# A mixture-of-experts and LoRA kernel: the first loads cut in halves on two queues, the first pairs of products reordered

### What is the reference?

```python
# x: 128 x 32 x 128 float32, router_logits (cond_8): 128 x 8
def _gemma_mlp(x, gate_w, up_w, down_w):          # H = 128, I = 512
    g = jnp.einsum('bsh,hi->bsi', x, gate_w)
    u = jnp.einsum('bsh,hi->bsi', x, up_w)
    return jnp.einsum('bsi,ih->bsh', jax.nn.gelu(g, approximate=True) * u, down_w)

rw = jax.nn.softmax(router_logits, axis=-1)
w, sel = jax.lax.top_k(rw, 2)
w = w / w.sum(axis=-1, keepdims=True)
dense_w = zeros((B, 8)).at[arange(B)[:, None], sel].add(w)
out = sum over 8 experts e of dense_w[:, e] * _gemma_mlp(x, skill_e)
out = out + _gemma_mlp(x, shared_gate, shared_up, shared_down)
x = x + out
# LoRA: R = 16, scale 2, mixed over 8 experts by the logits w = cond_8
out = jnp.einsum('btc,oc->bto', x, W_base) + b_base
h = jnp.einsum('btc,erc->bter', x, As)
lora = jnp.einsum('bter,eor,be->bto', h, Bs, w)
x = x + out + lora * 2.0
```

### What does the change do?

The first x tile is loaded in two halves, one issued by SyncE, one by ScalarE's queue; chunk 0 of the shared weights is loaded as its first 256 columns (the blocks of pair 0) and the rest; chunk 1 goes ahead of the constants. The tile of ones is 128 columns wide instead of 512, and it is multiplied six times instead of seven. The first U becomes a plain product. The third pair is written to the banks OB and D[0] instead of G[0] and U[0], so it waits for no Gelu or multiplication. On ScalarE the exponential of the logits goes ahead of both splits, and the split of chunk 1 ahead of the Gelu table; on VectorE the routing's steps up to the index of the largest go ahead of the low parts.

```diff
-WARM = 7
+WARM = 6
...
+        def g_bank(q):
+            return OB if q == 2 else G[q % 2]
+        def u_bank(q):
+            return D[0] if q == 2 else U[q % 2]
...
             sp.dma_start(logits[:], cond).then_inc(cond_in, 16)
+            sp.dma_start(acc[:, halves_of[0]], xT[:, halves_of[0]]).then_inc(x0_in, 16)
...
-            sp.dma_start(acc[:, 0:N], xT[:, 0:N]).then_inc(x0_in, 16)
+            load_shared(1)
             sp.dma_start(const_sb[:, 0:C_EARLY], const[:, 0:C_EARLY]).then_inc(const_in, 16)
-            load_shared(1)
             load_shared(2)
...
-            def plain_unit(v, after_step=()):
...
+            def first_unit():
+
+                raw, x = acc[:, 0:N], (x_hl[:, 0, 0:N], x_hl[:, 1, 0:N])
+                gate, up = ([slice((2 * j + k) * P, (2 * j + k + 1) * P) for j in range(NB)] for k in range(2))
+                pe.wait_ge(first_in, 16)
+                pe.wait_ge(x0_in, 32)
+                pe.matmul(G[0][:], sh_raw[:, gate[0]], raw, start=True, stop=True).then_inc(gate_done, 1)
+                pe.matmul(U[0][:], sh_raw[:, up[0]], raw, start=True, stop=True).then_inc(up_done, 1)
+
+                pe.wait_ge(sh_hi_done, 1)
+                pe.wait_ge(x_hi_done, 1)
+                pe.matmul(G[1][:], sh_hi[:, gate[1]], x[0], start=True, stop=False)
+                pe.wait_ge(x0_lo_done, 1)
+                pe.matmul(G[1][:], sh_hi[:, gate[1]], x[1], start=False, stop=False)
+                pe.wait_ge(sh_lo_done[0], 1)
+                pe.matmul(G[1][:], sh_lo[:, gate[1]], x[0], start=False, stop=True).then_inc(gate_done, 1)
+                product(U[1][:], (sh_hi[:, up[1]], sh_lo[:, up[1]]), x, True, True).then_inc(up_done, 1)
+
+                pe.wait_ge(sh_hi_done, 2)
+                for bank, c in ((g_bank(2), gate[2]), (u_bank(2), up[2])):
+                    pe.matmul(bank[:], sh_hi[:, c], x[0], start=True, stop=False)
+                    pe.matmul(bank[:], sh_hi[:, c], x[1], start=False, stop=False)
+                count_products()
+                pe.wait_ge(sh_lo_done[1], 1)
+                pe.matmul(g_bank(2)[:], sh_lo[:, gate[2]], x[0], start=False, stop=True).then_inc(gate_done, 1)
+                pe.matmul(u_bank(2)[:], sh_lo[:, up[2]], x[0], start=False, stop=True).then_inc(up_done, 1)
+                plain_down(0)
+
+                pe.wait_ge(gelu_done, 2)
+                product(G[1][:], (sh_hi[:, gate[3]], sh_lo[:, gate[3]]), x, True, True).then_inc(gate_done, 1)
+                pe.wait_ge(mul_done, 2)
+                product(U[1][:], (sh_hi[:, up[3]], sh_lo[:, up[3]]), x, True, True).then_inc(up_done, 1)
+                plain_down(1)
...
-            act.dma_start(sh_raw[:, 0:CH], shared_w[:, 0:CH]).then_inc(shared_in[0], 16)
+            act.dma_start(sh_raw[:, 0:2 * P], shared_w[:, 0:2 * P]).then_inc(first_in, 16)
+            act.dma_start(acc[:, halves_of[1]], xT[:, halves_of[1]]).then_inc(x0_in, 16)
+            act.dma_start(sh_raw[:, 2 * P:CH], shared_w[:, 2 * P:CH]).then_inc(shared_in[0], 16)
...
-            split_shared(0)
             act.wait_ge(negmax_ready, 1)
             act.activation(expd[:], logits[:], ACT.Exp, bias=negmax[:, 1:2], scale=1.0,
                            accum_out=expsum[:, 0:1]).then_inc(exp_done, 1)
             split_x(0)
+            split_shared(0)
+            split_shared(1)
             act.activation(unused[:, 1:2], g[3][:, 0:1], ACT.Gelu_apprx_tanh)
...
             early_gelu(0)
-            split_shared(1)
             early_gelu(1)
             split_x(1)
+            early_gelu(2)
             split_x(2)
-            early_gelu(2)
             split_shared(2)
...
-            dve.memset(g[3][:], 1.0).then_inc(warm_ready, 1)
+            dve.memset(g[3][:, 0:P], 1.0).then_inc(warm_ready, 1)
...
-            split_shared(0)
             dve.wait_ge(exp_done, 1)
             seen(step(dve.reciprocal(expsum[:, 1:2], expsum[:, 0:1])))
             seen(step(dve.tensor_scalar(probs[:], expd[:], expsum[:, 1:2], None, ALU.mult)))
-            split_x(0, x0_lo_done)
             seen(step(dve.max(top[:], probs[:])))
             found = step(dve.max_index(top_i[:], top[:], probs[:]))
+            split_x(0, x0_lo_done)
+            split_shared(0)
```

More of the change, by code:

```diff
@@ L232, in moe_lora_kernel @@
         dve_step = sem("dve_step")
+        first_in = sem("first_in")
         warm_ready, pos_ready = sem("warm_ready"), sem("pos_ready")
@@ L539, in table_products @@
                 last.then_inc(tables_done, 1)
-            plain_unit(0, [(1, count_products)])
+            first_unit()
             pe.wait_ge(x_hi_done, 2)
@@ L596, in split_x @@
             def split_x(t):
-                act.wait_ge(x0_in if t == 0 else x_in[t - 1], 16)
+                act.wait_ge(x0_in if t == 0 else x_in[t - 1], 32 if t == 0 else 16)
                 act.activation(x_hl[:, 0, t * N:(t + 1) * N], acc[:, t * N:(t + 1) * N], ACT.Copy
@@ L603, in split_shared @@
             def split_shared(k):
+                if k == 0:
+                    act.wait_ge(first_in, 16)
                 act.wait_ge(shared_in[k], 16)
@@ L694, in early_gelu @@
                 act.wait_ge(gate_done, q + 1)
-                act.activation(g[q % NB][:], G[q % 2][:], ACT.Gelu_apprx_tanh).then_inc(gelu_done, 1)
+                act.activation(g[q % NB][:], g_bank(q)[:], ACT.Gelu_apprx_tanh).then_inc(gelu_done, 1)
             early_gelu(0)
-            split_shared(1)
             early_gelu(1)
             split_x(1)
+            early_gelu(2)
             split_x(2)
-            early_gelu(2)
             split_shared(2)
@@ L1032, in plain_multiply @@
                 dve.wait_ge(up_done, q + 1)
-                dve.tensor_tensor(g[q % NB][:], g[q % NB][:], U[q % 2][:], ALU.mult).then_inc(mul_done, 1)
+                dve.tensor_tensor(g[q % NB][:], g[q % NB][:], u_bank(q)[:], ALU.mult).then_inc(mul_done, 1)
             normal_weights()
```

### What does the profiler show before the change?

How to read it: one execution, slowest core, us unless ns; L and a number is a source line. 1 busy time by engine, 2 the same in 40 slices (tenths; PEclk the granted TensorE clock), 3 DMA queues, 4 the chain that set the end, 5 groups by cost and what they waited for, 6 DMA issues and landing times.

```text
span 255.2 us, 5243 instructions
## 1 busy us (share of the span) xinstructions
PE 250.6 (98%) x1215; PEld 207.7 (81%) x1215; DVE 226.1 (89%) x403; ACT 179.6 (70%) x332; POOL 152.8 (60%) x461
## 2 busy tenths in 40 slices
PE   7999999999999999999999999999999999999995
PEld 6767898989898989898888888888888878888874
DVE  4789789998989998989999999999986898989892
ACT  6864877777777777777777787776856556666652
POOL 0796793948585949490864356534200999999000
PEclk9999999999999999999999999999999999999999
DMA  7805233343333333333333113330000001111112
GB/s 201 315 3 206 83 126 125 126 123 126 123 123 123 123 123 123 123 125 124 126 123 123 41 82 123 123 113 11 1 5 0 0 0 42 44 41 42 41 44 82
DMA packets 7186, 23.95 MB, mean 94 GB/s; under 512 B 1152, under 2 KB 1920, under 8 KB 7168
## 3 DMA queue, kind: packets, MB, share of 16 engines
q1 hardware_dynamic: 7024, 23.50, 26.9%
q10 hardware_dynamic: 144, 0.26, 0.3%
HBM read 21.66 MB, written 2.10 MB: 93 GB/s over the span
## 4 chain that ended last, share of the span: by engine, by line
PE 92%; DVE 4%; issue 1%; ACT 1%; DVEq 0%; ACTq 0%
PE D L365 9%; PE U L365 9%; PE G L366 9%; PE G L365 9%; PE U L366 9%; PE U L367 9%; PE G L367 9%; PE D L366 9%; PE D L367 9%; PE D L399 1%; PE OB L510 1%; PE OB L365 1%; PE OB L367 1%; PE OB L366 1%; DVE a_lo L943 1%
## 5 line engine op out<-in xcount | busy, mean ns | idle before, releaser
L1215 POOL CAST xg<-x_hl 128x64 fp32r x249 | 69.6, 330 | 32.9 <-issue 32.8
L642 ACT ACTIVATE g<-G 128x512 f32<-128x512 f32 (+1 forms) x94 | 55.6, 592 | 44.4 <-DVE a_lo L943 22.4
L957 DVE TENSOR_TENSOR g<-g,U 128x512 f32<-128x512 f32 (+1 forms) x94 | 63.5, 676 | 14.2 <-PE U L367 7.5
L943 DVE TENSOR_TENSOR a_lo<-g,a_hi 128x512 fp32r<-128x512 f32 (+1 forms) x97 | 68.6, 708 | 0.0
L629 ACT ACTIVATE a_hi<-g 128x512 fp32r<-128x512 f32 (+1 forms) x97 | 59.7, 616 | 0.7 <-DVE g L1111 0.7
L1265 POOL TENSOR_TENSOR w_raw<-y 128x32 f32 x128 | 39.1, 344 | 17.1 <-DVE y L971 17.1
L937 DVE TENSOR_TENSOR w_lo<-w_raw,w_hi 128x512 fp32r<-128x512 f32 x62 | 43.9, 709 | 0.3 <-ACT w_hi L623 0.3
L623 ACT ACTIVATE w_hi<-w_raw 128x512 fp32r<-128x512 f32 x69 | 43.0, 623 | 0.0
L365 PE MATMUL D<-a_hi,w_hi 128*128 128x512 f32 (+2 forms) x92 | 33.4, 364 | 0.2 <-DVE a_lo L943 0.2
L366 PE MATMUL D<-a_lo,w_hi 128*128 128x512 f32 (+2 forms) x92 | 32.5, 354 | 0.0
L367 PE MATMUL D<-a_hi,w_lo 128*128 128x512 f32 (+2 forms) x92 | 32.4, 353 | 0.0
(11 more groups left out here) (205 smaller groups left out, 504.0 us busy)
## 6 DMA issues: line engine op xcount, KB each, us to landing
w_raw<-skill_w SPq DMA_DIRECT2D x23, 768.0 KB, 4.3
acc<-xT SPq DMA_DIRECT2D x8, 256.0 KB, 6.3
out_dram<-w_raw SPq DMA_DIRECT2D x7, 256.0 KB, 2.0
y<-shared_w SPq DMA_DIRECT2D x2, 256.0 KB, 5.0
y<-shared_w ACTq DMA_DIRECT2D x1, 256.0 KB, 2.7
cond_er<-condT SPq DMA_DIRECT2D x16, 4.0 KB
out_dram<-w_raw SPq DMA_DIRECT2D x2, 128.0 KB, 1.7
const_sb<-const SPq DMA_DIRECT2D x1, 213.0 KB, 6.3
```

Source lines behind the costliest of these rows:

```text
L642: act.activation(g[(ring + j) % NB][:, 0:w], G[j % 2][:, 0:w], ACT.Gelu_apprx_tanh).then_inc(gelu_done, 1)
L943: dve.tensor_tensor(a_lo[a][:, 0:w], U[q % 2][:] if early else g[a][:, 0:w], a_hi[a][:, 0:w].bitcast(f32), ALU.subtract).then_inc(alo_done, 1)
L957: dve.tensor_tensor(U[j % 2][:] if early else g[a][:, 0:w], g[a][:, 0:w], U[j % 2][:, 0:w], ALU.mult).then_inc(mul_done, 1)
L1215: last = pool.tensor_copy(x[:, :, i * S:(i + 1) * S], x_hl[:, :, ds(row[i], S)])
```

### What were the times without the change?

| | |
|---|---|
| time, median of 3 runs | 257.23 us (256.90 to 258.04) |
| profiled execution: its time, and the span of its profile | 257.0 us, 255.2 us |
| PE busy | 250.6 us, 98% of the span, 1215 matmuls |
| DVE busy | 226.1 us, 89% |
| ACT busy | 179.6 us, 70% |
| POOL busy | 152.8 us, 60% |
| DMA | 23.95 MB, mean 94 GB/s |
| granted TensorE clock, every slice | 9 (0.9 or more of full speed) |

### Did it help?

The edit cost 0.55% of the run time.

The changed kernel takes 258.92 us as the median of 22 runs (257.42 to 259.72), the kernel before 257.56 us in the 22 runs beside them (256.32 to 258.16). The ratio is 1.0055, 95% interval 1.0039 to 1.0070: 1.36 us slower by the medians. The forecast was 256.9 us, with 257.9 us as its upper end.

What follows compares the result with a forecast made beforehand. TensorE was taken to bound the kernel almost throughout. The dropped product of ones and the dearer first U about cancel, leaving the 0.35 us earlier start: 257.23 - 0.35 = 256.9 us, range 256.1 to 257.9 us.

Steps and rivals of the forecast that it cites:

- should be there when the six products of ones end, near 4.0 us: Start of TensorE's work: the halves of x, with less ahead of them, land as the ones end, near 4.0 us.
- The earlier start of 0.35 us is what stays: Kernel start: the smaller tile of ones starts TensorE about 0.35 us earlier, the net gain after the other terms cancel.
- If the step up in speed follows TensorE's start: Early TensorE work: if so, the plain U lies partly before the step up and costs about 1.2 us.
- The first U, now a plain product, as dearer by 0.5 us: First U on TensorE: three matmuls, 0.69 us, become one plain product of about 1.2 us, 0.5 us more.
- The product of ones that was to pay for it: Ones on TensorE: one of seven products goes, saving 0.48 us, which about cancels the dearer first U.
- The way to the slower side: TensorE's start: late x or weights, 0.5 us hole, late step, both plain products 1.63 us: about 258.2 us; 0.05 slower by over 0.5%.
- The third pair found its banks free before: Third pair on TensorE: the new banks take away only waits that TensorE did not have, so no gain.
- the later Gelu still has slack: ScalarE: first Gelu moves from 6.53 to about 7.3 us; the first down product, at 10.37 us, still has slack.

### Why was the prediction wrong?

The main cause: the change opened a hole in TensorE's work at its start, and TensorE then stayed at half speed for longer. The products of ones that TensorE multiplies ahead of the real work end near 4.0 us instead of at 4.83 us, the first tile of x lands at 4.71 us, TensorE stands idle for 0.84 us (the hole), and its step from 0.43 us to 0.23 us a matmul of 512 columns comes at about 9.2 us instead of 6.4 us. That the hole is what costs is shown from both sides. The kernel before with two products of ones fewer, and nothing else changed, took 258.88 us (ratio 1.0049), as long as the changed kernel's 258.92 us (1.0055). The changed kernel with two more of them took 257.92 us (1.0014), which can't be told from the kernel before.

Point by point:

- **The halves of x "should be there when the six products of ones end, near 4.0 us": this is the step that failed.** In the kernel before, x landed at about 4.5 us, 3.3 us after its issue and about 0.1 us before the first G started; ScalarE's copy of x starts there, at 4.48 us. No row of the prediction had a landing, so nothing carried the 4.0 us; it took half the bytes for less time. The half on SyncE's queue needed 3.51 us, more than the 3.3 us of the whole tile. There were more and smaller packets (7474 for 7186 in all, 2464 for 1920 of them under 2 KB), but no run shows that these are the reason. The Trainium skill, page "DMA: Bandwidth & Descriptors", section "Issuing engines are not separate DMA queues", says that DMAs "will ultimately run on the same 16 DMA engines and interleave with each other, regardless of the engine that started them"; the trace agrees, in that the second queue brought x no earlier. Even the whole x, at 4.44 us in the changed kernel with the loads of before, would have come too late for ones that end at 4.0 us: that kernel had a hole of 0.57 us.
- **"The earlier start of 0.35 us is what stays": it did not.** The ones came 0.4 us earlier, but the first G, which has to have x, started at 4.84 us as against 4.62 us in order of time, 0.22 us later. With the small tile of ones alone, the kernel before took 257.30 us against 257.39 us.
- **"If the step up in speed follows TensorE's start": it did not where there was a hole.** With the ones begun at 1.07 us it came at about 9.2 us; before, with the ones begun at 1.48 us, at about 6.4 us. Along the chain that ended last, G, U and the second G took 4.74 us instead of 3.01 us: the plain U 1.02 us more (1.71 for 0.69 us), the second G 0.29 us more and the first G 0.42 us more, of which about half is its later start. The Trainium skill, page "TensorE: Matmul & The Clock Gate", section "What's actually happening", states that half speed is the default and activity releases it, and that the place of the transition varies from run to run. The trace agrees on both. Every profile begins at the slower speed: a product of ones takes 0.43 us (2.50, 2.93, 3.36 and 3.79 us for five, six, seven and eight), a quarter of what a plain product of four times the columns takes at its slowest, 1.71 us. And with the same work up to 4.83 us the first G took 1.63 us in one kernel and 1.04 us in another.
- **The first U, now a plain product, as dearer by 0.5 us** was mis-sized because of that: 1.02 us in this profile. By itself it is not the cause: with the plain U alone put into the kernel before, U took 0.86 us, and the kernel 257.43 us (0.9997). The product of ones that was to pay for it is worth 0.43 us by the series above, not 0.48 us, and as x came late it paid for nothing: its time became part of the hole.
- **The way to the slower side was named and sized too low.** It had a late x, a hole of 0.5 us and a late step, for 258.2 us, with a chance of 0.05 of being over 0.5% slower, which is what came (1.0055). Its sum, 0.94 us for U (1.63 for 0.69 us) and 0.5 us for the hole less 0.48 us for the product of ones, also leaves out the 0.35 us that the prediction gives to the earlier start; with them the same terms make 257.8 us. The hole was 0.84 us, the first G ran at half speed to its end, and the second G for most of its length.
- **"The third pair found its banks free before", and the later Gelu still has slack: this holds.** The first Gelu came at 8.62 us and not at the forecast 7.3 us, since ScalarE now waits for weights ahead of it (with the loads of before it still came at 8.52 us). But behind its first product TensorE shows two waits of 0.2 us each, as it did before, and from the first plain down product on, the profile takes 244.8 us against 245.0 us.

What stays open: how long a hole must be to cost. With holes of 0.57 and 0.65 us two kernels took 257.54 us (1.0015, 0.9989 to 1.0041) and 258.88 us (1.0049, 1.0028 to 1.0070), and their intervals overlap. The runs gather near 256.5, 257.7 and 259.1 us, and a hole makes the slowest group more frequent rather than certain: above 258.3 us lay 3 of the 97 runs of the kernel before, 4 of 12 with the hole of 0.57 us, 17 of 22 of the changed kernel. So how much of the 1.36 us belongs to the cut loads, which add about 0.3 us to the hole (x at 4.71 us for 4.44 us), and how much to the ones that end earlier, is not settled. Either way it acts through the hole: whole loads and a hole of 0.88 us took 258.85 us (1.0068), and cut loads with eight products of ones 257.92 us (1.0014). Nor does any run have fewer products of ones without a hole. The changed kernel with seven of them, as many as before, had a hole of 0.67 us and took 258.45 us (1.0033, 1.0008 to 1.0058), so their number alone does not explain the loss. The step itself is read from one execution of each kernel.

### What carries over to other kernels?

Filler work ahead of the first real product has to last until that product's inputs have landed: read the landing time from the trace before cutting the filler, and leave it too long rather than too short, since one product too many costs, as an estimate, at most its own 0.43 us, and two too few cost 1.15 us here. In the kernel before, the filler and the load end together, so an earlier start of the filler alone gained nothing that could be measured (257.30 for 257.39 us). An earlier start of an engine is worth nothing while the next thing it needs is a load with a time of its own. Cutting a load in halves on two queues didn't make the whole arrive earlier here (3.5 us against 3.3 us); compare the landing of the last half with that of the whole.

### What was not expected of the hardware?

- Taking work away from the busiest engine made the kernel slower by 1.15 us (258.88 for 257.73 us).
- The granted clock on the profile's page reads 9 in all slices, while the distance of two matmuls shows the half clock until 6.4 us in the kernel before and 9.2 us in the changed one. Here the distances of single matmuls had to be read.
- The kernel before spreads from 256.3 to 258.2 us by itself, and the place of that step may be the reason, though no run isolates it: two kernels with the same work up to 4.83 us had it about 1 us apart, and their spans were 255.2 and 254.5 us.
- In the changed kernel an addition of one element a partition on VectorE took 1.23 us:

```profile
7.32 1.23 DVE L834 TENSOR_TENSOR topsum<-top 128x1 f32<-128x1 f32 x1
```

It took 0.14 us before. It ran beside a split of chunk 1 on GpSimd and ended with it, at 8.55 and 8.53 us:

```profile
7.27 1.26 POOL L1166 TENSOR_TENSOR sh_lo<-y,sh_hi 128x512 fp32r<-128x512 f32 x1 [0.63 <-ACT sh_hi L615]
```

ScalarE's table load ran at the same time (7.21 to 8.49 us), but it isn't needed for the two ends to agree. In the changed kernel with the loads of before, the addition took 0.24 us and ended at 6.57 us with another GpSimd instruction, half a microsecond before the table load began:

```profile
5.83 0.74 POOL L1156 CAST b_rep<-const_sb 128x128 fp32r<-128x128 f32 x1 [5.37 <-DMA const_sb<-const]
6.33 0.24 DVE L830 TENSOR_TENSOR topsum<-top 128x1 f32<-128x1 f32 x1
```

The two ends agree within 0.02 us in all five profiles with the new order on VectorE. No run took GpSimd's work away, and in the changed kernel TensorE did not wait for the addition.
